# A 16-head attention and feed-forward kernel: the attention output turned and scaled by 32x32 block transposes on VectorE, and its small steps placed elsewhere in the job

## The diff under test

The steps o_first, o_second and o_t, in which TensorE transposed the output through aux with a copy by ScalarE on one or two sides, are gone. VectorE now reads each half of o_bank with one transpose of 32x32 blocks (take_o), takes the reciprocals of the sums and multiplies in the turned layout (scale_o), and turns the whole back with a second block transpose (turn_o), which gives o_t for the output projection. So that a 32x32 block holds what belongs together, heads are assigned to rows in another order, every quad has its own columns in the value blocks, and the columns of ones move for the second half. The ScalarE copies out of o_bank and aux are gone, and ScalarE takes both exponentials of a unit before the steps. The steps stand after other units (norms in the middle of a job and no longer first, wo earlier), and VectorE's work is cut into smaller pieces and put between the diagonal multiplies of the units. The values are placed with one copy, not two. The mask of kind B stays as it was.

```diff
     nxt = next_kind(n)
     post = n > 0
     if kind_of(n) == "A":
-        steps = [(0, "norms"), (0, "pre_xt"), (1, "q"), (2, "k")]
+        steps = [(0, "pre_xt"), (1, "q"), (2, "k")]
         if post:
-            steps += [(3, "o_second"), (4, "o_t")]
+            steps += [(4, "wo")]
         if nxt == "B":
             steps += [(5, "q_swapped")]
+        steps += [(6, "norms")]
         if post:
-            steps += [(6, "wo")]
-        steps += [(7, "v")]
+            steps += [(8, "post_xt")]
+        steps += [(9, "v")]
         if post:
-            steps += [(10, "post_xt")]
-        steps += [(11, "o_first")]
-        if post:
-            steps += [(12, "ffn_k"), (13, "ffn_r"), (15, "ffn_v")]
+            steps += [(11, "ffn_k"), (12, "ffn_r"), (14, "ffn_v")]
         return steps
-    steps = [(0, "norms")]
+    steps = []
     if nxt:
         steps += [(0, "pre_xt"), (1, "q"), (2, "k")]
-    steps += [(3, "o_second"), (3, "o_t")]
+    steps += [(3, "wo")]
     if nxt:
         steps += [(4, "q_swapped")]
-    steps += [(5, "wo")]
+    steps += [(5, "norms")]
     if nxt:
-        steps += [(5, "v")]
-    return steps + [(7, "post_xt"), (8, "o_first"), (9, "ffn_k"), (9, "ffn_r"), (11, "ffn_v")]
+        steps += [(6, "v")]
+    return steps + [(7, "post_xt"), (9, "ffn_k"), (10, "ffn_r"), (11, "ffn_v")]
 
 
 AUX_PROLOGUE = ["w_sum_t", "w_lat_t", "pre_xt", "q", "w_kk", "w_vv", "k", "v"]
-AUX_TAIL = ["o_second", "o_t", "wo", "post_xt", "ffn_k", "ffn_r", "ffn_v"]
+AUX_TAIL = ["wo", "post_xt", "ffn_k", "ffn_r", "ffn_v"]
 AUX_AT = {(-1, name): i for i, name in enumerate(AUX_PROLOGUE)}
...
+
+        v_heads = sb("v_heads", [P, 2, 4, TILES, GROUPS, 32])
+        v_shared = sb("v_shared", [P, 2, TILES, 4, 32])
         probs = sb("probs", [P, 4, GROUPS, S])
-        o_raw = sb("o_raw", [P, 2, S])
+
+        o_blocks = sb("o_blocks", [P, 2, S])
...
+
+        def sum_column(quad):
+            return (2 * HD if quad < 2 else 0) + quad % 2
...
                     for v, name in ((QM, "q"), (QP, "q"), (KP, "k"), (KM, "k")):
                         round_part(pool, v, n + 1, (aux_emptied, copied(n, name)))
                         rest_part(pool, v, n + 1)
-                    square(n + 1)
                 elif nxt == "B":
                     shared_key(n + 1)
                     roped_query(n + 1)
                 if n:
                     root("post", n)
-                if nxt == "B":
+                if nxt:
                     square(n + 1)
                 if n:
                     act_square(n)
...
-            def copy_o(n, half):
-                act.wait_ge(products_done, unit_base(n) + UNITS[kind_of(n)] // 2 * (half + 1))
-                act.activation(o_raw[:, half, :], o_bank[:], ACT.Copy).then_inc(o_copied, 1)
-
             def step(n, name):
                 dst = {"pre_xt": ln["pre"]["xt"][:, 1:1 + S], "post_xt": ln["post"]["xt"][:, 1:1 + S],
-                       "o_t": o_t[:], "ffn_r": gate[:]}.get(name)
+                       "ffn_r": gate[:]}.get(name)
                 if dst is not None:
                     act.wait_ge(aux_filled, copied(n, name))
                     fn, scale = (ACT.Tanh, 0.5) if name == "ffn_r" else (ACT.Copy, 1.0)
...
             for n in range(JOBS):
-                kind = kind_of(n)
-                for u in range(UNITS[kind]):
+                for u in range(UNITS[kind_of(n)]):
                     exponentials(n, u, 0)
-                    if u == 1 and n:
-                        copy_o(n - 1, 1)
-                    if u == UNITS[kind] // 2 + 1:
-                        copy_o(n, 0)
+                    exponentials(n, u, 1)
                     for at, name in aux_steps(n):
                         if at == u:
                             step(n, name)
-                    exponentials(n, u, 1)
-            copy_o(JOBS - 1, 1)
             for name in AUX_TAIL:
                 step(JOBS, name)
             general(act, general_act)
                     ...
-                elif name == "o_first":
-                    pe.wait_ge(o_copied, 2 * n + 1)
-                    tiles_of(lambda t, c: pe.transpose(aux[:, c], o_raw[:, 0, c], ident))
-                elif name == "o_second":
-                    pe.wait_ge(o_copied, 2 * n)
-                    tiles_of(lambda t, c: pe.transpose(aux[:, c], o_raw[:, 1, c], ident))
-                elif name == "o_t":
-                    tiles_of(lambda t, c: pe.transpose(aux[:, c], o_tok[:, t, :], ident))
                 elif name == "wo":
                     wo = w["wo_a"] if done_kind == "A" else w["wo_b"]
+                    pe.wait_ge(o_turned, n)
                     tiles_of(lambda t, c: pe.matmul(aux[:, c], o_t[:, c], wo, start=True, stop=True))
                 elif name == "ffn_k":
                     pe.wait_ge(mixed_k, n)
...
-                half, second = quad // 2, quad % 2
+                half = quad // 2
                 if u == 0:
                     pe.wait_ge(v_placed, n + 1)
                 if u % (2 * per_quad) == 0 and n + half:
-                    pe.wait_ge(o_copied, 2 * n + half)
+                    pe.wait_ge(o_taken, 2 * n + half)
                 first, final = u % (2 * per_quad) == 0, u % (2 * per_quad) == 2 * per_quad - 1
                 tiles = [(part, 0, 0 if kind == "A" else part * P)]
                 if kind == "B" and part == 2:
...
-                        v = v_heads[:, buf, kt, half, second, j, :] if kind == "A" else v_shared[:, buf, kt, second, :]
+                        v = v_heads[:, buf, quad, kt, j, :] if kind == "A" else v_shared[:, buf, kt, quad, :]
...
-                keep_warm((2, 2, 3, 20, 4, 4, 0)[k])
+                keep_warm((6, 20, 4, 4, 0)[k])
...
             def ln_stats(side, b, count):
+                ln_sums(side, b)
+                ln_variance(side, count)
+
+            def ln_sums(side, b):
+                for t in range(TILES):
+                    last = dve.bn_stats(ln[side]["stats"][:, t, :], X[:, b, t, :])
+                last.then_inc(lns[side]["stats"], 1)
+
+            def ln_variance(side, count):
                 t_, s_ = ln[side], lns[side]
-                for t in range(TILES):
-                    last = dve.bn_stats(t_["stats"][:, t, :], X[:, b, t, :])
-                last.then_inc(s_["stats"], 1)
                 even, odd = t_["stats"][:, :, 1], t_["stats"][:, :, 4]
                 dve.wait_ge(s_["stats"], count)
...
-            def ln_normalise(side, b, count):
+            def ln_normalise(side, b, count, tiles=range(TILES)):
                 t_, s_ = ln[side], lns[side]
                 dve.wait_ge(s_["rstd"], count)
-                for t in range(TILES):
+                for t in tiles:
                     last = dve.tensor_scalar(t_["normed"][:, t, :], X[:, b, t, :], t_["mean"][:, t:t + 1],
                                              t_["rstd"][:, t:t + 1], ALU.subtract, ALU.mult)
-                last.then_inc(s_["normed"], 1)
+                if TILES - 1 in tiles:
+                    last.then_inc(s_["normed"], 1)
 
             def folded_free(variants, n):
...
-                for second in range(2):
-                    if kind_of(n + 1) == "A":
-                        src = flat_ap(aux, HD * second, (64, 2 * TILES), (2 * HD, GROUPS), (1, HD))
-                        dst = v_heads[:, buf, :, :, second, :, HD * second:HD * second + HD]\
-                            .rearrange("p t a g c -> p (t a) g c")
-                    else:
-                        src = flat_ap(aux, 0, (P, TILES), (1, HD))
-                        dst = v_shared[:, buf, :, second, HD * second:HD * second + HD]
-                    last = dve.tensor_copy(dst, src)
-                    if second == 1:
-                        last.then_inc(aux_emptied, 1)
+                if kind_of(n + 1) == "A":
+                    src = flat_ap(aux, 0, (32, TILES * GROUPS), (HD, 4), (1, HD))
+                    dst = flat_ap(v_heads, buf * 4 * TILES * P, (32, TILES * GROUPS), (TILES * P + HD, 4), (1, HD))
+                else:
+                    src = flat_ap(aux, 0, (P, TILES), (0, 4), (1, HD))
+                    dst = flat_ap(v_shared, buf * TILES * P, (P, TILES), (32 + HD, 4), (1, HD))
+                dve.tensor_copy(dst, src).then_inc(aux_emptied, 1)
                 dve.wait_ge(aux_emptied, copied(n, "v"))
                 dve.sem_inc(v_placed, 1)
 
-            def normalise_o(n, half, name, done):
-
-                cols = aux[:].rearrange("p (g c) -> p g c", c=32)
-                filled(n, name)
-                dve.reciprocal(inv_sum[:], cols[:, :, 2 * HD:2 * HD + 2]).then_inc(inv_done, 1)
-                dve.wait_ge(inv_done, 2 * done + half + 1)
-                for second in range(2):
-                    dst = flat_ap(o_tok, 64 * half + HD * second, (P, TILES), (2 * HD, GROUPS), (1, HD))
-                    src = flat_ap(aux, HD * second, (P, TILES), (32, GROUPS), (1, HD))
```

(247 more changed lines are left out.)

2 lines of the change are left out of this document (removed).

## The program it belongs to

```python
x = x + attn_a(layernorm(x))     # 16 heads of 8, latent keys and values, distance decay, no mask
x = x + ffn(layernorm(x))
x = x + attn_b(layernorm(x))     # 16 query heads, one shared key and value head, rotary, causal
x = x + ffn(layernorm(x))

# in both attentions, per head, and then over all heads:
attn = softmax(scores, axis=-1)
out = einsum('bhqk,bhkd->bhqd', attn, vh)
out = out.transpose(0, 2, 1, 3).reshape(B, S, D_MODEL)
out = out @ Wo

# ffn(x):
r = sigmoid(xr @ W_r.T);  k = xk @ W_k.T     # xr, xk mix x with its previous token
out = r * (square(relu(k)) @ W_v.T)
```

## The kernel as it stood

| | |
|---|---|
| time, median of 3 | 724.24 us (724.01 to 725.82) |
| the profiled execution's own time | 725.95 us |
| its span | 724.2 us |
| TensorE (PE) busy | 634.8 us (88%) |
| TensorE weight loads (PEld) busy | 261.6 us (36%) |
| VectorE (DVE) busy | 365.7 us (51%) |
| ScalarE (ACT) busy | 454.6 us (63%) |
| GpSimd (POOL) busy | 218.0 us (30%) |
| chain that ended last | PE 68%, DVE 19%, ACT 6%, issue 3%, POOL 3% |
| mean granted TensorE clock | 0.93 of full speed |

### One profiled run, no edit

One profiled execution on the slowest core, in us unless ns is written; L12 is line 12 of the kernel. 1 busy time (PEld: TensorE's weight loads), 2 busy tenths in 40 slices (PEclk: granted clock), 3 DMA queues, 4 the chain that ended last, 5 costly groups with the idle time before them and its releaser, 6 DMA issues.

```text
span 724.2 us, 12613 instructions
## 1 busy us (share of the span) xinstructions
PE 634.8 (88%) x5093; PEld 261.6 (36%) x5093; DVE 365.7 (51%) x1078; ACT 454.6 (63%) x545; POOL 218.0 (30%) x223
## 2 busy tenths in 40 slices
PE   5688999999998999999989979989897989989894
PEld 4422323333333323323333434433343433334463
DVE  3655656665767566565736244262524425241425
ACT  1297768888788867868864545556554554656630
POOL 4240504134151503314233151422315142241011
PEclk9998979999999989989997999979999897989998
DMA  8230301203030200200001010000101000010000
GB/s 283 99 117 1 117 1 39 80 9 110 1 117 2 102 15 24 94 1 13 22 1 34 1 34 12 24 15 15 34 16 34 1 20 28 15 34 16 1 16 18
DMA packets 30269, 29.25 MB, mean 40 GB/s; under 512 B 3168, under 2 KB 28928, under 8 KB 30080
## 3 DMA queue, kind: packets, MB, share of 16 engines
q1 hardware_dynamic: 30208, 28.41, 11.8%
HBM read 4.80 MB, written 2.10 MB: 10 GB/s over the span
## 4 chain that ended last, share of the span: by engine, by line
PE 68%; DVE 19%; ACT 6%; issue 3%; POOL 3%; DMA 0%; DVEq 0%; POOLq 0%; SPq 0%
PE o_bank L801 24%; PE scores L770 6%; PE aux_bank L709 5%; ACT probs L664 5%; PE scores L777 5%; PE scores L764 4%; PE scores L761 4%; DVE post_normed L893 3%; PE aux_bank L731 2%; PE aux_bank L734 2%; DVE scores L865 2%; PE aux_bank L705 2%; DVE post_stats L870 2%; PE aux_bank L702 2%; PE scores L807 2%
## 5 line engine op out<-in xcount | busy, mean ns | idle before, releaser
L664 ACT ACTIVATE probs<-scores 128x1024 f32<-128x1024 f32 (+1 forms) x448 | 409.6, 974 | 137.4 <-DVE scores L865 71.6
L801 PE MATMUL o_bank<-probs,v_heads 128*32 128x512 f32 x1024 | 144.9, 639 | 9.3 <-ACT o_raw L639 8.8
L865 DVE TENSOR_TENSOR scores<-scores,pack_rest 128x256 f32<-128x256 f32 x256 | 105.1, 428 | 83.6 <-PE scores L764 81.9
L801 PE MATMUL o_bank<-probs,v_shared 128*32 128x512 f32 (+3 forms) x1024 | 98.3, 482 | 0.0
L764 PE MATMUL scores<-stack 32*128 32x256 f16 (+3 forms) x512 | 77.7, 306 | 4.8 <-ACT probs L664 4.8
L564 POOL TENSOR_TENSOR act_k<-relu_k 128x512 f32<-128x512 f32 x16 | 16.6, 1039 | 176.9 <-DVE relu_k L988 176.9
L770 PE MATMUL scores<-stack 32*128 32x384 f16 (+2 forms) x384 | 67.7, 350 | 0.5 <-ACT probs L664 0.5
L761 PEld LDWEIGHTS scores<-stack 32*128 32x128 f16 x384 | 18.0, 91 | 124.0 <-ACT probs L664 91.5
L777 PE MATMUL scores<-mask 128*128 128x128 bf16 x384 | 61.2, 233 | 0.0
L761 PE MATMUL scores<-stack 32*128 32x256 f16 (+2 forms) x384 | 55.1, 286 | 4.7 <-ACT probs L664 3.9
L770 PEld LDWEIGHTS scores<-stack 32*128 32x128 f16 x384 | 18.3, 92 | 89.7 <-ACT probs L664 55.5
(11 more groups left out here) (117 smaller groups left out, 826.6 us busy)
## 6 DMA issues: line engine op xcount, KB each, us to landing
stack<-parts SPq DMA_DIRECT2D x160, 128.0 KB, 2.1
out_dram<-residual SPq DMA_DIRECT2D x8, 256.0 KB, 2.3
pack_rest<-pack_rest_dram SPq DMA_DIRECT2D x1, 1742.0 KB, 7.7
pack_fold<-pack_fold_dram SPq DMA_DIRECT2D x1, 512.0 KB, 4.8
stack<-stack SPq DMA_DIRECT2D x8, 64.0 KB, 1.9
pack_first<-pack_first_dram SPq DMA_DIRECT2D x1, 272.0 KB, 2.9
residual<-x_dram SPq DMA_DIRECT2D x1, 256.0 KB, 3.2
mask<-mask_dram SPq DMA_DIRECT2D x1, 64.0 KB, 4.1
```

Of the source, the lines that this page charges most:

```text
L664: act.activation(dst, src, ACT.Exp, scale=scale / (LIFT * LIFT)).then_inc(exp_done, 1)
L801: last = pe.matmul(o_bank[32 * j:32 * j + 32, q0:S], v, probs[:, g % 4, j, col:col + S - q0], start=first, stop=final and kt == 3)
L865: dve.tensor_tensor(blocks, blocks, table_ap("diag_decay", 2), ALU.mult).then_inc(diag_done, 1)
```

## Forecast, written ahead of the run

The prediction took TensorE to set the pace almost everywhere, as long as VectorE did not make it wait. From 724 us it took 33 of transposing work and 19 of waits: 672 us, between 654 and 696.

## Measured

Faster: a run takes 11.5% less time than it did.

The changed kernel takes 641.45 us (638.11 to 641.74) against 724.12 us for the kernel before: a ratio of 0.885 with a 95% interval of 0.882 to 0.888, or 82.7 us less. The profiled executions span 636.3 and 724.2 us.

The account below looks back on a forecast made before the run.

Parts of the forecast that it names:

- Direction: The whole kernel: the change makes it faster, chance 0.94; no change 0.02, slower 0.04.
- the case against it: VectorE, kind A: block transposes at 2.5 us delay diagonal multiplies, jobs grow 2 us net, about 735 us; slower 0.04.
- The term for TensorE's work: TensorE, every job: the three transposing steps removed, 33.3 us busy, nearly all in line with scores and products.
- The term for the waits: TensorE's waits at o_tok, pre_normed, post_normed: 35.5 us go or shrink; new waits and less cover leave 19.

## Review

### Why the prediction was right in direction and too small

**The measured outcome and its main cause.** The kernel went from 724.1 to 641.5 us (of its 16 jobs the first eight are of kind A and the last eight of kind B). Somewhat more than half of that is the new order of the steps: put into the kernel before by itself, with the output still turned on TensorE, it took 678.2 us, 46 us less. In seven jobs of kind B and six of kind A the same number of matmuls then took 32.4 us less of TensorE's busy time and left 20.3 us less idle, because pauses went and with them most of the time at 1.2 GHz (granted clock 0.91 to 0.99 in kind B, 0.94 to 0.97 in kind A). The rest, 36.7 us, is the turning by block transposes, which takes TensorE's transposes and their waits away. The turning by itself took 691.3 us at best, 34 us less, and 716.1 us with one VectorE read of the output placed badly. Together they took TensorE's idle time in seven jobs of kind B from 35.5 to 5.6 us, of which the order alone gives the way to 20.6.

**Direction and the case against it.** Faster was right. The danger named, block transposes of 2.5 us that hold up the diagonal multiplies, did not occur: one takes 0.71 us where 0.69 was assumed. VectorE's busy time grew by 46 us where 25 were forecast; the multiply and the reciprocal were hardly cheaper (14.1 and 11.1 us, before 15.6 and 11.4), and passes with a scalar operand grew by waiting for GpSimd (last section). What it cost TensorE are its new waits, 7.8 us for the turned output and 5.6 us for the placed values.

**The term for TensorE's work: near in the sum, wrong as a mechanism.** The prediction took the 33.3 us of transposes as time on the path, on the ground that TensorE sets the pace almost everywhere. It does so in kind B and not in kind A: with the new order in place in both, taking the turning off TensorE took 16.4 us from its busy time in six jobs of kind A, and the jobs became 3.7 us shorter (238.9 to 235.3). With 12 bare transposes per job put back into TensorE's queue in the changed kernel, without copies or waits, it took 639.4 us, no more than without them. At full clock they cost 0.4 us in a job of kind A and 1.2 us in one of kind B, some 13 us in all, and the fuller queue halved the time at 1.2 GHz. The transposes and the wait before the last of them (8.3 us) were counted at 41.6 us together, and the turning is worth 34 to 37 us in the runs. That these are near is partly luck: at full clock a job of kind B gains 4.1 us by it, of which the bare transposes are 1.2, and the rest is the waits and gaps that the turning steps bring.

**The term for the waits: right cause, far too small.** This step failed, together with the clock that it left out (below). Of the 35.5 us of waits that were to go or shrink the prediction kept 19, which leaves some 11 us for the new order beside the 8.3 of the transposing step; measured by itself the new order gives 46 us. TensorE's idle time fell by 26.4 us in the whole change (89.4 to 63.0): by 29.9 us in seven jobs of kind B, against a rise of 7.2 us in six of kind A. The prediction split it over both kinds and expected new waits to give back nearly half. In kind B only one small wait came back, 5.6 us behind the placed values.

**The term that was missing: the clock.** The larger part of what the new order gives is busy time, and the prediction has no term for it. The granted clock of 0.88 stood in its own row for kind B, and it was left as it was. It is not a constant. In the kernel before, TensorE is idle for 0.44 us and then for 1.10 us of two windows, the clock falls in the second, and it stays at half speed for some 10 us behind it, though TensorE is busy throughout. (Columns of this and the next rows: window in us; length; busy time of TensorE's matmuls and weight loads, VectorE, ScalarE and GpSimd with their instructions; granted clock; DMA share; GB/s.)

```profile
90.00:92.00 2.00, 1.56 (x18) 0.38 (x16) 1.93 (x7) 2.00 (x3) 0.00 (x0) 1.00 0.00 0
92.00:94.00 2.00, 0.90 (x8) 0.23 (x8) 0.43 (x1) 2.00 (x4) 0.00 (x0) 0.75 0.00 0
94.00:96.00 2.00, 2.00 (x13) 0.39 (x6) 0.14 (x1) 1.03 (x2) 0.00 (x0) 0.50 0.00 0
...
98.00:100.00 2.00, 2.00 (x13) 0.40 (x6) 1.26 (x4) 1.23 (x2) 0.00 (x0) 0.50 0.00 0
...
102.00:104.00 2.00, 2.00 (x11) 0.40 (x4) 1.62 (x4) 0.68 (x1) 0.00 (x0) 0.69 0.00 0
```

What that costs is read from like jobs of the changed kernel, two of kind A and two of kind B:

```profile
154.36:192.64 38.28, 34.13 (x292) 11.21 (x288) 29.89 (x83) 32.69 (x35) 13.46 (x15) 1.00 0.17 59
192.64:234.91 42.27, 38.58 (x293) 12.52 (x288) 29.89 (x84) 32.80 (x35) 13.47 (x15) 0.88 0.15 51
421.58:459.03 37.45, 36.65 (x308) 15.65 (x306) 20.52 (x51) 22.72 (x28) 13.83 (x14) 0.86 0.08 24
493.56:526.69 33.13, 32.33 (x308) 14.70 (x306) 20.43 (x51) 22.61 (x28) 13.83 (x14) 1.00 0.09 27
```

A job of kind A with 10 us at 1.2 GHz is 4.0 us longer, one of kind B 4.3 us: 0.4 us for each. The kernel before's own executions are of that size: from clock 0.929 to 0.913 it went from 720.0 to 728.2 and 731.5 us, for some 23 us more at 1.2 GHz. Where waits remain, a slow stretch costs the job less, since TensorE's slower work takes up part of them: jobs of kind B in the kernel before with 10 us at 1.2 GHz took 42.2 to 42.9 us, where with a pause filled one ran at full clock in 40.4, so about 0.2 us for each. (In the one of 42.2 us TensorE was idle for 3.6 us, in one with 3 us at 1.2 GHz for 6.0.) In TensorE's busy time, the 101 us before and 55 us after are worth about 19 us (46 x 0.4), an estimate. The sum with what was measured: 33.3 us of transposes, 26.4 us of idle time and 28.2 us of shorter matmuls are the 87.9 us between the spans, and some 19 of the last 28 are the clock by this estimate; the other 9 were not taken apart.

**That the pauses bring the clock down: tested, in part.** The kernel before with the new order alone keeps the number of matmuls and takes pauses away, and the clock rose in kind B from 0.91 to 0.99. With one pause of the kernel before filled by eight useless transposes per job of kind B, it went from 725.7 to 708.9 us; of the 19.0 us between the profiled executions 11.0 are in seven jobs of kind B, where the clock rose from 0.91 to 0.97, and 10.3 in six jobs of kind A, where nothing was changed and the clock was higher in that execution (other stretches lost 2.3). With VectorE's read of the output moved ahead of other work in the kernel with the turning alone, it went from 716.1 to 691.3 us; in seven jobs of kind B 13.0 us of idle time went, and the same matmuls took 9.3 us less. The page "TensorE: Matmul & The Clock Gate" of the Trainium skill says in "What's actually happening" that the throttled state is the default and that activity releases it; the two runs with useless work added agree (granted clock 0.905 to 0.929 became 0.948 to 0.965, and 0.949 to 0.957 became 0.973 to 0.984). The same section puts the penalty of the clock's ramp at "<1% of a typical kernel span"; it says this of the warm-up, and here it does not cover the whole: 101 us at 1.2 GHz are up to 40 us by the 0.4 above, 5.6% of the span, because the clock fell again and again.

**What stays open.** Which pause brings the clock down was not settled: the kernel with the turning alone and the early read had less idle time in kind B than the kernel before (22.7 us in seven jobs, before 35.5) and a lower clock (0.84, before 0.91), so taking TensorE work away while pauses stay may lower it too. The pieces of the new order (norms moved, wo earlier, ScalarE's two exponentials first, VectorE's work cut up) were not tried one by one. That holds for kind A too, where at full clock a job took 40.4 us before and 38.9 with the new order alone, and with the block transposes 39.0 in the old order and 38.3 in the new.

### What to carry to other kernels

Where TensorE is near 90% busy and its granted clock is below 1 in single stretches, look for its short waits in those stretches first: each costs itself and often several microseconds at half clock behind it, at up to 0.4 us for each here. Judge taken-away TensorE work by what then bounds the stage, and not at its busy time (16.4 us less of it in six jobs gave 3.7 us here); work that leaves while the pauses stay can be given back by the clock, and useless work inside a pause can be a gain. Read the clock by stage in both profiles before a gain is put down to an edit: with an edit in kind B alone, kind A took 10 us less here, by a higher clock in that execution. When a change moves work to another engine, the read that frees a buffer goes ahead of everything that nobody waits for.

### What the hardware showed that was not expected

Work added to TensorE made a kernel faster: with 64 more transposes of 128x128 in the kernel before, 725.7 us became 708.9, and 11 of the 19 us between the profiled executions are in the jobs where they stand.

VectorE passes of one tensor with a scalar operand (TENSOR_SCALAR), from SBUF to SBUF, wait for a GpSimd operation that is under way. In the changed kernel a pass over 128x4 elements takes 0.17 us alone and up to 1.13 us beside GpSimd, and ends as the GpSimd operation ends (start us, us):

```profile
497.17 1.28 POOL L601 TENSOR_TENSOR folded<-folded 128x512 f32<-128x512 f32 x1 [0.16 <-DVE folded L916]
497.35 1.13 DVE L871 TENSOR_SCALAR post_mean<-post_mean_sum 128x4 f32<-128x4 f32 x1
```

The pass started at 497.35 ends at 498.48, GpSimd's at 498.45. The same pass took 170 ns in every job of the kernel before and 651 ns on average after: eight of its 16 now fall beside GpSimd's work and take 1.13 us, the other eight 0.17. The normalisation went from 506 to 620 ns for the same reason. In the changed kernel's trace its 36 passes with no GpSimd operation under way took 0.33 to 0.34 us, and the 28 beside one 0.67 to 1.08 us; in the kernel before only 15 of 64 fell beside one. Not every pass between SBUF and SBUF is held: beside GpSimd the reciprocals still took 0.34 us and the block transposes of the scaled output 0.70.
